# Chunk schedule, first one-hots, Q pieces and third layer of a graph attention and one-hot FFN kernel

## What was changed

- Units of x are carried from chunk 2 on instead of from chunk 0, with three units in chunks 12, 24, 36 and 48. Chunk 1 is placed in its own turn of the loop instead of in the next. ScalarE takes 16 chunks of the histogram, from chunk 16 on, instead of 18 from chunk 2 on.
- The one-hots of the first sixteen tiles are made on VectorE straight from the records and turned by transposes on TensorE, instead of from rows stored to DRAM and read back. The first and last node of every tile come from TensorE in four steps of the loop instead of one, and ScalarE does the copy, the square and the second copy of the rows that VectorE did.
- Q is loaded in pieces of 8, 8, 8, 4, 5, 7 and 9 windows instead of six of 8 and one of 1; four of them come ahead of the tiles instead of three, and the late ones are issued from SyncE's queue.
- The third layer of the FFN, for a pair of windows 8 products with 4 columns each, becomes four products with 32 columns of weights, one with the rest of the weights for all four, a copy by ScalarE and one transpose.

```diff
@@ -198,17 +198,17 @@
         s_sc = sems("s_sc", 4)
 
 
-        on_act = [c % 11 in (2, 7) for c in range(NCH)]
+        on_act = [16 <= c < 93 and c % 5 == 1 for c in range(NCH)]
         hv_at = [sum(2 - on_act[i] for i in range(c + 1)) for c in range(NCH)]
         ha_at = [sum(on_act[:c + 1]) for c in range(NCH)]
 
         unit_h = {NCH - 12: 0}
         first = len(unit_h)
         unit_s = {}
-        for c in range(NCH):
-            unit_s[c, 0] = first
-            unit_s[c, 1] = first + 1
-            first += 2
+        for c in range(2, NCH):
+            for k in range(3 if c in (12, 24, 36, 48) else 2):
+                unit_s[c, k] = first
+                first += 1
...
@@ -328,7 +334,7 @@
             return max(k, default=-1), max(v, default=-1)
 
         def lot_at(c):
-            return BK[0][0:tn[0], 0:128] if c == 0 else BK[4 + (c - 1) % 4][0:tn[c], 0:128]
+            return BK[3][0:tn[0], 0:128] if c == 0 else BK[4 + (c - 1) % 4][0:tn[c], 0:128]
...
@@ -488,11 +501,13 @@
                 if c == 8:
                     q.wait_ge(s_widr, 16)
                     e.dma_start(widr[:, :], widd[0:T].rearrange("(a t) -> a t", a=1).broadcast_to([8, T])).then_inc(s_widr, 16)
-                for k in range(2):
+                for k in range(3):
                     if (c, k) in unit_s:
                         unit(unit_s[c, k])
 
 
+            q.wait_ge(s_wb, 8)
+            e.dma_start(fwd, fw).then_inc(s_fws, 16)
             for c in range(NCH - 4, NCH):
                 q.wait_ge(s_sc[c % 4], sc_at[c])
             q.wait_ge(s_pj, 3 * W)
@@ -511,6 +526,7 @@
 
             for b_ in range(4):
                 recs(b_)
+            e.dma_start(recR[:, 64 * REC:T * REC], rec2[:, 64 * REC:T * REC]).then_inc(s_rec, 16)
 
             def save_rows(c, sm_):
                 n = tn[c]
@@ -536,9 +552,6 @@
             q.wait_ge(s_idb, 3)
             flags(0)
             flags(1)
-            e.dma_start(recR[:, 64 * REC:T * REC], rec2[:, 64 * REC:T * REC]).then_inc(s_rec, 16)
-            q.wait_ge(s_wb, 8)
-            e.dma_start(fwd, fw).then_inc(s_fws, 16)
             q.wait_ge(s_flag, 4)
             e.dma_start(keepd.rearrange("(a t) -> a t", a=1), keepS[0:1, :]).then_inc(s_kd, 16)
             q.wait_ge(s_kd, 16)
@@ -547,6 +560,15 @@
             for c in range(1, 7):
                 save_rows(c, s_ss1)
 
+            def late_q(k, done):
+
+                q.wait_ge(s_rd, done)
+                w0, w1 = QW[k]
+                w1 = min(w1, W - 1)
+                e.dma_start(Qall[:, w0:w1, :], Qd[128 * w0:128 * w1, :].rearrange("(w p) n -> p w n", p=128)).then_inc(s_q[k], 16)
+                if k == 6:
+                    e.dma_start(Qall[0:106, W - 1, :], Qd[(W - 1) * 128:N, :]).then_inc(s_q[k], 16)
+
             for b_ in range(2, NB):
...
@@ -556,6 +578,16 @@
                     recs(b_)
                 q.wait_ge(s_rm, 4 * b_ - 4)
                 rows5(b_)
+                if b_ == 2:
+                    q.wait_ge(s_sfb, 7)
+                    q.wait_ge(s_lot, 7)
+                    q.wait_ge(s_lfe, 1)
+                    q.wait_ge(s_ss, 32)
+                    q.wait_ge(s_ss1, 192)
+                    late_q(4, 0)
+                    late_q(5, 26)
+                    q.wait_ge(s_qz, 1)
+                    late_q(6, 31)
                 q.wait_ge(s_m2, b_ - 1)
...
@@ -780,17 +813,9 @@
             for i in range(3):
                 q.wait_ge(s_st[i], 16 * W + 16)
 
-            def load_q(k):
-
-                if k < 6:
-                    e.dma_start(Qall[:, 8 * k:8 * k + 8, :], Qd[1024 * k:1024 * k + 1024, :].rearrange("(w p) n -> p w n", p=128)).then_inc(s_q[k], 16)
-                else:
-                    e.dma_start(Qall[0:106, W - 1, :], Qd[(W - 1) * 128:N, :]).then_inc(s_q[k], 16)
-
-            load_q(0)
-            load_q(1)
-            load_q(2)
-
+            for k in range(4):
+                w0, w1 = QW[k]
+                e.dma_start(Qall[:, w0:w1, :], Qd[128 * w0:128 * w1, :].rearrange("(w p) n -> p w n", p=128)).then_inc(s_q[k], 16)
 
             def one_hot_T(k):
 
@@ -798,21 +823,22 @@
                 q.wait_ge(s_q1, 4 * k - 4)
                 e.activation(ohT[k % 2], OHB.rearrange("p (t n) -> p t n", n=128), ACT.Relu).then_inc(s_oh, 1)
 
-            def tile_ends():
-
-                q.wait_ge(s_lfe, 1)
-                for i in range(2):
-                    e.copy(tAB[i][0:8, :], PS[0:8, 2048 + 1024 * i:2048 + 1024 * i + T]).then_inc(s_lfe, 1)
-
-            def late_q(k):
-
-                q.wait_ge(s_flag, 18)
-                q.wait_ge(s_kd, 16)
-                q.wait_ge(s_sfb, 7)
-                q.wait_ge(s_lot, 7)
-                q.wait_ge(s_ss1, 192)
-                q.wait_ge(s_qz, 1)
-                load_q(k)
+            def tile_ends(i):
+
+                q.wait_ge(s_ends, ends_base + i + 1)
+                e.copy(tAB[i][0:8, :], PS[0:8, 2048 + 1024 * i:2048 + 1024 * i + T]).then_inc(s_lfe, 1)
+
+            def rows_a(c):
+
+                n = tn[c]
+                k = c % 2
+                q.wait_ge(s_lot, c + 1)
+                q.wait_ge(s_sfb, c - 1)
+                q.wait_ge(s_wm, 3)
+                e.copy(rows3[0:n, c, 0, :], lot_at(c))
+                e.activation(sqf[k][0:n, :], lot_at(c), ACT.Square).then_inc(s_u2, 1)
+                q.wait_ge(s_u2, c + 1)
+                e.copy(rows3[0:n, c, 1, :], sqf[k][0:n, :]).then_inc(s_sq, 1)
 
...
@@ -886,11 +915,17 @@
             def f_h2r(g, k_):
                 C = 256 * len(pair(g))
                 q.wait_ge(s_h2, 2 * g + k_ + 1)
-                q.wait_ge(s_h3, g)
+                q.wait_ge(s_o3, o3_base + g)
                 if k_ == 0:
                     e.activation(h2[0][:, 0:C], BK[4][:, 0:C], ACT.Relu).then_inc(s_h2r, 1)
                 else:
                     e.activation(h2[1][0:C // 4, 0:128], BK[5][0:C // 4, 0:128], ACT.Relu).then_inc(s_h2r, 1)
+
+            def f_oc(g):
+                C = 64 * len(pair(g))
+                q.wait_ge(s_o3, o3_base + g + 1)
+                q.wait_ge(s_h3, g - 1)
+                e.copy(oT[g % 2][0:C, :], BK[6][0:C, 0:128]).then_inc(s_oc, 1)
 
             def f_xs(w):
...
@@ -1183,17 +1219,19 @@
                     s_ab_of(c + 3)
                 if c + 1 < NCH:
                     s_scan_of(c + 1)
-                if 1 <= c < NCH:
+                if (c, 0) in unit_s:
                     unit(unit_s[c, 0])
                 for j in range(9):
-                    if c >= 2:
+                    if c >= 3:
                         place(c - 1, j)
                     if 1 <= c < NCH and j < chn[c]:
                         s_rank_of(c, j)
-                if c == 0:
-                    unit(unit_s[c, 0])
-                if (c, 1) in unit_s:
-                    unit(unit_s[c, 1])
+                if c == 1:
+                    for j in range(9):
+                        place(1, j)
+                for k in (1, 2):
+                    if (c, k) in unit_s:
+                        unit(unit_s[c, k])
 
...
@@ -1266,22 +1304,25 @@
                 nonlocal nv
                 n = tn[c]
                 lo_ = rows3[0:n, c, 0, :]
-                q.wait_ge(s_lot, c + 1)
-                e.tensor_copy(lo_, lot_at(c)).then_inc(s_u2, 1)
-                q.wait_ge(s_u2, c + 1)
-                e.tensor_tensor(sqf[0:n, :], lo_, lo_, ALU.mult).then_inc(s_v, 1)
+                q.wait_ge(s_sq, sq_base + c + 1)
                 e.tensor_tensor(sfb[0:n, c, 1:128], lo_[:, 1:128], lo_[:, 0:127], ALU.is_equal).then_inc(s_v, 1)
                 e.memset(sfb[0:n, c, 0:1], 1.0).then_inc(s_v, 1)
-                nv += 3
-                q.wait_ge(s_v, nv)
-                e.tensor_copy(rows3[0:n, c, 1, :], sqf[0:n, :]).then_inc(s_v, 1)
-                nv += 1
-                e.tensor_scalar(sfb[0:n, c, :], sfb[0:n, c, :], -1.0, BIG, ALU.add, ALU.mult).then_inc(s_v, 1)
+                nv += 2
+                e.tensor_tensor(rows3[0:n, c, 2, :], sqf[c % 2][0:n, :], rows3[0:n, c, 1, :], ALU.subtract).then_inc(s_v, 1)
                 nv += 1
                 q.wait_ge(s_v, nv)
-                e.tensor_tensor(rows3[0:n, c, 2, :], sqf[0:n, :], rows3[0:n, c, 1, :], ALU.subtract).then_inc(s_sfb, 1)
-
-            one_hot_rows(0)
+                e.tensor_scalar(sfb[0:n, c, :], sfb[0:n, c, :], -1.0, BIG, ALU.add, ALU.mult).then_inc(s_sfb, 1)
+
+            def first_oh(k):
+
+                q.wait_ge(s_rb[0], 16)
+                q.wait_ge(s_fws, 16)
+                q.wait_ge(s_rm, k)
+                for j in range(4):
+                    e.tensor_tensor(oh[j], iotaF[:, :], rec4[:, 4 * k + j, 8:9].broadcast_to([128, 128]), ALU.is_equal).then_inc(s_fo1, 1)
+
+            first_oh(0)
+            first_oh(1)
             for k in range(2):
...
@@ -1521,12 +1562,16 @@
                     pick(b_)
                 if at == 4:
                     less(b_)
-                if 7 <= s < 11:
```

(176 more changed lines are left out.)

1 line of the change is left out of this document (added).

## What the kernel has to compute

```python
def layernorm(x, eps=1e-5):
    m = x.mean(-1, keepdims=True)
    v = x.var(-1, keepdims=True)
    return (x - m) / sqrt(v + eps)

# x [6250, 512] f32; src, dst [100000] int32, sorted by dst; edge_attr [100000, 8] f32; H = 8, DK = 64
h = layernorm(x)
q = (h @ Wq + bq).reshape(n, 8, 64)
k = (h @ Wk + bk).reshape(n, 8, 64)
v = (h @ Wv + bv).reshape(n, 8, 64)
# rows = src, cols = dst: the softmax of a node runs over the edges that have it as src
logits = einsum('ehd,ehd->eh', q[rows] / 8, k[cols]) + edge_attr
p = exp(logits - segment_max(logits, rows)[rows])
att = p / segment_sum(p, rows)[rows]
y = segment_sum(att[:, :, None] * v[cols], rows)
x = x + y.reshape(n, 512) @ Wo + bo

# FFN: of layernorm(x) nibbles are decoded (argmax over 16 columns), two positions of 160
# features each go through three layers of Wa (add) and of Ws (subtract), with relu after
# the first two; of the third layer only columns 100 and 101 are used
y_add = pipeline(x_ge, Wa, ba)
y_sub = pipeline(x_ge, Ws, bs)
y = where(m_add, y_add, where(m_sub, y_sub, x_ge))
# round(y[..., 100]) of both positions becomes one-hots in 2 x 16 columns, y[1, 101] a carry
x = x + ffn(layernorm(x))
```

## Where the time went without the edit

| | |
|---|---|
| median of 3 runs (lowest to highest) | 3284.25 us (3281.26 to 3288.97) |
| the profiled execution: its own time, its span | 3285.35 us, 3283.5 us |
| busy over the span: TensorE, VectorE, ScalarE, GpSimd | 88%, 87%, 66%, 67% |
| granted TensorE clock, mean | 0.939 of full speed |
| 0 to 100 us: TensorE, VectorE, ScalarE busy | 48.6, 88.6, 84.9 us |
| 100 to 200 us: TensorE, VectorE, GpSimd busy | 98.0, 92.9, 61.0 us |
| 400 to 1000 us: TensorE, VectorE, GpSimd busy | 507.7, 436.3, 459.1 us |
| 1100 to 1160 us (the turn): TensorE, VectorE, GpSimd busy | 9.3, 13.8, 33.9 us |
| 1160 to 1250 us: VectorE busy, granted clock | 67.9 us of 90, 0.85 to 0.88 |
| 1300 to 2830 us: VectorE busy | 1528.8 us of 1530 |
| 3000 to 3150 us: TensorE, VectorE, ScalarE busy | 150.0, 121.8, 65.0 us |

### Profiler output for the unedited kernel

One profiled execution on the slowest core, in us unless ns is written; L12 is line 12 of the kernel. 1 busy time (PEld: TensorE's weight loads), 2 busy tenths in 40 slices (PEclk: granted clock), 3 DMA queues, 4 the chain that ended last, 5 costly groups with the idle time before them and its releaser, 6 DMA issues.

```text
span 3283.5 us, 63179 instructions
## 1 busy us (share of the span) xinstructions
PE 2905.6 (88%) x12048; PEld 1714.0 (52%) x12048; DVE 2864.3 (87%) x20475; ACT 2182.9 (66%) x7678; POOL 2210.5 (67%) x2512
## 2 busy tenths in 40 slices
PE   4898888888888169999999999999999999989999
PEld 3554554554554025555555555555555555555555
DVE  8987777777777369999999999999999999997887
ACT  8432222222222029999999999999999999964443
POOL 0477777777777647787877787878778778741111
PEclk6898888889889689999999999999999999999999
DMA  6343333333333388888888888888888888822221
GB/s 186 88 131 107 107 107 107 106 104 107 107 105 92 129 281 295 264 263 258 262 260 262 258 263 260 264 261 263 258 258 265 264 259 262 259 91 69 74 78 70
DMA packets 259288, 615.97 MB, mean 188 GB/s; under 512 B 69755, under 2 KB 80327, under 8 KB 258642
## 3 DMA queue, kind: packets, MB, share of 16 engines
q0 software_dynamic: 144832, 443.72, 43.0%
q1 hardware_dynamic: 107718, 155.40, 15.9%
q10 hardware_dynamic: 6348, 12.80, 1.1%
HBM read 550.28 MB, written 61.49 MB: 186 GB/s over the span
## 4 chain that ended last, share of the span: by engine, by line
DVE 48%; POOL 23%; issue 14%; PE 12%; DMA 1%; DVEq 1%; ACT 1%; SPq 0%; POOLq 0%; ACTq 0%
DVE big L1298 26%; POOL rec_scratch L635 23%; DVE big L1408 12%; PE banks L1932 5%; PE banks L1994 2%; DVE big L1021 1%; DVEq L1408 1%; DVE big L1393 1%; PE banks L1920 1%; DVE small L1360 1%; PE banks L2013 1%; DVE big L1026 1%; DVE small L1366 1%; PE banks L1997 1%; DMA big<-q_scratch 1%
## 5 line engine op out<-in xcount | busy, mean ns | idle before, releaser
L837 ACT ACTIVATE big<-big,small 128x65 f32<-128x65 f32 x6564 | 1604.8, 343 | 4.8
L656 POOL DMA_INDIRECT big<-kv_scratch,small x832 | 842.7, 1013 | 367.0 <-DVE big L1298 208.0
L1298 DVE SCALAR_TENSOR_TENSOR big<-banks,big 128x64 f32<-128x64 f32 x6656 | 1028.3, 213 | 33.8 <-PE banks L1859 29.0
L635 POOL DMA_INDIRECT rec_scratch<-big,small x782 | 775.4, 992 | 329.6 <-issue 237.8
L1859 PE MATMUL banks<-big,small 128*128 x1664 | 889.2, 617 | 63.0 <-DVE big L1298 46.6
L1911 PE MATMUL banks<-big,small 128*128 128x260 f32 x3328 | 881.2, 388 | 46.2 <-POOL small L663 21.5
L1911 PEld LDWEIGHTS banks<-big,small 128*128 128x128 f32 x3328 | 614.9, 190 | 450.8 <-issue 278.2
L1766 PE MATMUL banks<-big 128*128 128x512 f32 (+1 forms) x1176 | 601.7, 659 | 29.7 <-DVE big L1011 29.7
L1408 DVE SCALAR_TENSOR_TENSOR big<-big,loS,banks 128x520 f32 x832 | 619.1, 744 | 6.7 <-PE banks L1911 4.0
L663 POOL TENSOR_SCALAR small<-iotaF,small 128x128 f32<-128x128 f32 x832 | 526.1, 632 | 55.1 <-PE banks L1911 29.3
L1298 DVE DVE_READ_ACCUMULATOR big<-banks,big 128x1 f32 x6656 | 519.0, 78 | 0.0
(11 more groups left out here) (263 smaller groups left out, 2768.7 us busy)
## 6 DMA issues: line engine op xcount, KB each, us to landing
rowR<-lo_rows SPq DMA_DIRECT2D x97, 256.0 KB, 3.8
big<-src_rows SPq DMA_DIRECT2D x97, 256.0 KB, 3.4
big<-in_x_dram SPq DMA_DIRECT2D x96, 256.0 KB, 4.2
big<-kv_scratch,small POOLq DMA_INDIRECT x832, 5.3
rec_scratch<-big,small POOLq DMA_INDIRECT x782
kv_scratch<-big SPq DMA_DIRECT2D x48, 260.0 KB
q_scratch<-big SPq DMA_DIRECT2D x48, 256.0 KB
kv_scratch<-big SPq DMA_DIRECT2D x48, 256.0 KB
```

What stands on the lines that cost most here:

```text
L635: e.indirect_dma_start(recd, bass.IndirectOffsetOnAxis(ap=ridx[:, c % 4, j:j + 1], axis=0), rec[:, 8 * c + j, :], None).then_inc(s_sc[c % ...
L656: e.indirect_dma_start(KV[:, vat(t):vat(t) + YW + D], None, KVd, bass.IndirectOffsetOnAxis(ap=recB[b_ % 4][:, t % 16, 9:10].bitcast(i32), ...
L837: ins = e.activation(heads(Vr(t), h, h + 1), heads(Vr(t), h, h + 1), ACT.Copy, scale=ph[:, h:h + 1])
L1298: ins = e.scalar_tensor_tensor(k_, QB[t % 2][:, 64 * h:64 * h + 64], 1.0, k_, ALU.mult, ALU.mult, accum_out=Lr[t // 16 % 2][:, t % 16, h:h ...
```

## Measured

Run time went down by 0.93%.

The kernel after takes 3252.84 us, median of 4 runs (3251.91 to 3259.15), against 3282.76 us (3279.82 to 3288.97, 4 runs) of the kernel before on the same chip: a ratio of 0.9907, 95% interval 0.9894 to 0.992. It is faster by about 30 us, where 57 us were forecast. The profiled execution has a span of 3250.8 us, 32.7 us less than before.

What follows compares the result with a forecast made beforehand. Limits: GpSimd's scatters in the sort, gathers and queues in the turn, then full VectorE, TensorE in the tail. 13 + 18 + 26 = 57 us, 3284 to 3227 us, range 3200 to 3252 us.

Steps and rivals of the forecast that it cites:

- The turn: Between the sort and the full tiles: 8 us from the first one-hots and 10 us from the Q stall, 18 together.
- The first half of the step: Start of the turn: one-hots built from records need no store (5.38 us) or load (3.27 us); K gathers then limit; 8 us.
- The second half: In the turn: the 17.63 us stall for a late piece of Q shrinks, tiles 24 to 27 find theirs loaded; 10 us.
- The tail: Output stretch, TensorE full at 13.89 us for each of 25 pairs: the turned third layer saves 26 us in all.
- The saving of a pair: Third layer in the tail: four quarters at 1.76 us become 0.6 us plus some exposed weight loads; about 1.05 us saved.
- The fear that ScalarE's copy would make TensorE wait in every pair: Tail, part of the strongest way to the other side: 1.5 us wait, each pair 0.4 us slower, 10 us; slower 0.03.
- The sort: GpSimd's scatters: their early gap nearly closes (8 us) and the first scatter comes some 5 us earlier; 13 us counted.
- The forecast that VectorE would be full and unchanged behind the turn: Tiles after the turn: VectorE is full until about 2830 us and nothing changes there.

## Looking back

### Why the prediction was wrong

The direction was right and the size was not: 57 us were forecast, a time of 3227 us, and about 30 us came. The main cause of what came is the turned third layer of the tail: put alone into the kernel before it took 19.2 us off (3265.2 against 3284.4 us), 15 us of them in the tail itself by its trace. The schedule of the sort alone took 9.8 us off (3274.6 us). By the traces of before and after the 32.7 us between their spans are 10.0 us of the sort, 6.1 us of the turn and the tiles, and 16.6 us of the tail, where 13, 18 and 26 us were forecast. So of the 24 us that are missing 12 belong to the turn, 9 to the tail and 3 to the sort.

**The turn (forecast 18 us, the step that failed most).** The turn is the stretch between the sort and the full tiles. The forecast gave it 8 us for the first one-hots (the turned rows that pick the nodes of a tile), made on the spot instead of stored and read back, and 10 us of the stall for a late piece of Q. By the traces the lead at tile 48 is 5.4 us beyond the sort's 10, 8.1 us beyond it in a second profile, and 6 us in both at the last sum. The start of each tile's logits shows how it was won and lost (us; worked out from the records of both traces):

| tile | before | after | lead of after |
|---|---|---|---|
| 0 | 1155.4 | 1141.2 | 14.2 |
| 22 | 1206.3 | 1186.7 | 19.6 |
| 24 | 1221.1 | 1189.3 | 31.9 |
| 26 | 1225.5 | 1199.9 | 25.6 |
| 38 | 1251.9 | 1228.2 | 23.7 |
| 40 | 1255.5 | 1239.4 | 16.1 |
| 48 | 1271.3 | 1255.9 | 15.4 |

The first half of the step said that without the round trip for the first one-hots the logits would start 8 us sooner; it was 4.2 us, because the load of the remaining records, 3840 KB, was now issued 0.5 us ahead of the first gather, which then took 13 us. With that load held back until the first gather had landed the logits did start another 9 us sooner, but VectorE then waited 9.12 us before tile 3 and the time stayed where it was (3252.95 against 3252.14 us). So once the round trip was gone, the bytes that have to pass set the time.

The second half said that 10 us of the stall for Q would go. They did go, before tile 24: there the lead jumps to 31.9 us. All of it was given back, 6.3 us by tile 26, where VectorE waits for gathers that share the queues with the late pieces of Q, and 7.6 us before tile 40, where TensorE waits for the last piece. The first of these waits of VectorE (timeline; the second is 7.48 us, behind TensorE):

```profile
1196.61 0.23 DVE L1339 SCALAR_TENSOR_TENSOR big<-banks,big 128x64 f32<-128x64 f32 x1 [6.09 <-DMA big<-kv_scratch,small]
```

Two windows of the kernel after show the engines beside the queues (busy us of TensorE, its weight loads, VectorE, ScalarE and GpSimd, granted clock, share of the DMA engines, GB/s):

```profile
1190.00:1230.00 40.00, 31.96 (x98) 18.11 (x99) 29.87 (x264) 31.88 (x130) 29.44 (x37) 0.91 1.00 362
1230.00:1240.00 10.00, 2.72 (x4) 1.51 (x5) 2.52 (x27) 1.62 (x7) 2.37 (x3) 0.71 0.51 172
```

For 40 us the queues are full (share 1.00) and VectorE works 29.87 us; then it works 2.52 of 10 us while TensorE waits for the last packets of the last piece. By then the bulk of the piece had passed: of the 2.34 MB that moved from 1228 to 1240 us only 0.20 MB went over the queue of the pieces and 2.13 MB over that of the gathers, the last of which GpSimd had issued at 1231.54 us. The forecast did say that the bytes share the queues with the gathers, and still counted 10 us: it priced one wait and not the next one that the same bytes would set. The two parts of the cause were measured. With six of the last large piece's eight windows left out the stretch of the tiles is 9 to 12 us shorter. With the last two pieces released 9 and 20 us earlier and no byte less, the kernel takes 3245.69 instead of 3252.14 us; the wait before tile 40 fell from 7.48 to 5.31 us in one pair of profiles and from 5.27 to 0.88 us in another. So the last pieces were both too many bytes and released too late; how much belongs to each isn't settled, since the early release wins 6.5 us by the medians and 2.4 and 3.1 us in the tiles' part of the two pairs of traces. Why the last packets came so late isn't settled either.

The Trainium skill says in DMA: Bandwidth & Descriptors, Queues, rings and completion order, that each DMA engine goes round-robin between the queues that have work. The trace agrees: from 1190 to 1238 us the gathers' queue moved 10.57 MB and the queue with the pieces of Q 5.58 MB, side by side, so a piece asked for late isn't served first.

**The tail (forecast 26 us).** The mechanism was right: TensorE sets the pace, and the output products shrink. Two terms were mis-sized. The saving of a pair is 0.82 us and not 1.05: the new products were counted by their columns, 0.27 + 0.21 + 0.11 us with a small allowance, and took 0.36 + 0.42 + 0.11 + 0.05. The product with 128 columns of weights took twice its 0.21 us, and beside it the timeline has 0.30 us of weight loads; that these loads are what it waited for is read from their length, no run tests it. And the saving was counted for all 25 pairs. From 2952.43 to 3244.11 us before, from 2936.65 to 3211.17 after, 21 pairs take 13.89 and 13.07 us each, 17.2 us less; what follows to the end takes 39.4 us before and 39.6 after. There nothing else is at hand for TensorE, and the new way over ScalarE stands in the chain. The last pair of after (chain that ended last):

```profile
3244.58 0.41 PE banks L2078 x4
3244.99 0.37 PE banks L2079 x2
3245.36 0.02 issue
3245.39 0.27 ACT big L928
3245.65 0.04 issue
3245.70 0.29 PE banks L2085
```

The copy and the transpose add 0.27 + 0.29 us and two steps of issue behind the products, which take 0.78 us; the third layer's products in the last pair of before take 0.93 us in its chain, with nothing behind them. The fear that ScalarE's copy would make TensorE wait in every pair wasn't borne out: in the full pairs it lies behind the next products, and the chain shows 0.05 us of issue for it.

The Trainium skill's page TensorE: Matmul & The Clock Gate, LDWEIGHTS (loading the stationary operand), says that the time of a weight load goes by its columns. The trace agrees in kind but not in proportion: a load of 32 columns has a median of 108 ns in the new products, one of 128 columns 186 ns.

**The sort (forecast 13 us).** It gave 10.0 us. The forecast said that without units of x in the first chunks GpSimd's gap between its first scatters would nearly close (8 us) and that the first scatter would come 5 us earlier. The gap shrank by 6.1 us, to 3.51; the first scatter came 1.6 us earlier. It waits for VectorE, which counts the histogram of all chunks and was busy for 40.00 of the 40 us from 50 to 90 in both kernels; the units had taken little of its time, since three instructions of their statistics, 2 us, stand in the first 110 us of either trace. The other 2 us are scatters that took less (773.3 us busy against 775.4), which is no more than executions of one sort differ by: 770.9 to 775.0 us in the profiles with the new one.

The forecast that VectorE would be full and unchanged behind the turn, to 2830 us, was right: 1528.47 us busy of the 1530 from 1300 on, against 1528.78 before.

### What to carry to other kernels

When one stall for a transfer is to be removed, look what the same bytes will hold up next: list the consumers in order, with the time at which each needs its data, and price the stretch by its full queues and not by the one wait. A small product can cost more than its columns say (0.42 instead of 0.21 us here), so it is priced from a measured one of the same shape, weights included. Where a saving comes once in each turn of a pipeline, leave the last turns out of the sum: there nothing is left to overlap with. And two profiles of one kernel can differ by 2 us in one wait (7.48 and 5.27 us here), so small shares are read from several executions.

### What the runs showed of the hardware

With a load of 3840 KB issued 0.5 us ahead of it the first gather took 13.15 us to its landing, while the gathers that followed in the full stretch took a median of 7.3 us; with the load held back until the first gather had landed, it was a later gather that had to wait, 9 us again. With the late pieces of Q issued on SyncE's queue within 21 us, a load of 32 KB of flags behind them held that queue for 9.78 us while it was issued, where it took 0.52 us later. With the same pieces issued within 2 us, the last load behind them (212 KB of Q) held it for 14.65 and 13.62 us. And the last piece, issued 20 us earlier, landed only some 4 us earlier, with the gathers beside it on the DMA engines. The issues of the flags in the kernel after:

```profile
1209.77 9.78 SPq L541 DMA_DIRECT2D loS<-seg_flags  x1
...
1224.43 0.52 SPq L541 DMA_DIRECT2D loS<-seg_flags  x1
```
